# Two of Mamba's depthwise convolutions on VectorE from PSUM, and the attentions' values moved by SyncE and ScalarE

## The chip, the cores and the metric

The kernel runs on the eight cores of one Trainium2 chip. Each core does the same program on its own eight images out of 64. The metric is the device time in microseconds of the slowest core. Lower is better.

## The reference

The reference is a small vision tower in float32. A tokenizer (a strided convolution and a deformable convolution) turns each 96 x 96 image into 36 tokens of 192 channels. Four blocks follow, each added to its input: a Mamba block run in both directions, an attention with a router and a GELU feed-forward, a rotary attention with 12 heads, and a mixture of eight experts with a shared one. A layer norm precedes each.

What the change touches in Mamba is the part between the input projection and the scan:

```python
xz = h @ in_w.T
u, z = jnp.split(xz, 2, axis=-1)                 # 384 channels each
up = jnp.pad(u, ((0, 0), (D_CONV - 1, 0), (0, 0)))
uc = conv_b + sum((conv_w[:, k] * up[:, k:k + Ls, :] for k in range(D_CONV)))   # 4 taps
u = jax.nn.silu(uc)
dbl = u @ xproj_w.T                              # 12 columns of dt, 16 of B, 16 of C
delta = jax.nn.softplus(dt @ dt_w.T + dt_b)
# scan over the tokens, for each of 16 states:
hst = dA * hst + (d_t * u_t)[..., None] * B_t[:, None, :]
```

In both attentions it touches how the values reach the product with the probabilities, `softmax(q k) @ v` with 12 heads of 16 channels and 36 tokens an image.

## The kernel before, in words

Each engine has an instruction stream of its own, written out by hand, and the streams meet at semaphores: `wait_ge(sem, n)` holds an engine's stream until the count is reached, and `.then_inc` counts at the end of an instruction. Nothing is reordered by a planner: the order of the lines is the order of the work on that engine. A core has TOK = 288 tokens (8 images of 36), held in the free dimension; Mamba's 384 channels are three tiles (DT = 3) of 128 partitions. A PSUM bank holds 512 columns.

**Mamba's front** (`mamba`, L871). TensorE projects the three tiles of u into three banks (L1086). VectorE copies tile 0 and tile 2 out of PSUM to `u_pre` (L1326), ScalarE tile 1 (L1192). TensorE convolves tiles 0 and 1, with the four taps as diagonal matrices (`conv`, L1005); VectorE convolves tile 2 from `u_pre` with one scaling and three multiply-adds (`own_conv`, L1317 and L1320). ScalarE applies SiLU to each (L1130), in the order of `SILU_ORDER`, and TensorE accumulates the x projection in the same order (`xproj`, L1014). From its result ScalarE takes the rows of B and C (`rows`, L1143), VectorE those of dt (`dt_rows`, L1266), and TensorE broadcasts the first rows of B and C by matmuls (`first_row`, L1041) between the three products of dt (L1027). ScalarE loads another activation table between the last SiLU and `rows`. TensorE then makes the gates' projection (`gates`, L1047) and the three convolutions of the other direction (`other_conv`, again L1005), which are not needed until the second half of the scans; ScalarE copies these results out (`copy_gates`, L1134; `copy_conv`, L1138) between the decays of the first units.

**The scans.** There are 32 units: 16 states for each direction. For a unit n, ScalarE makes the decays (`decays(n)`, L1186) into one of two PSUM buffers `hs`, GpSimd the products of `du` and the row of B (L1256, four buffers), VectorE the scan (L1299) and the product with the row of C (`times_c`, L1307, into one of two buffers `prod`; in every third unit GpSimd does it, L1242), and TensorE sums the products in `ps_y` with an identity matmul (`total`, L1067). A product may overwrite its buffer once TensorE has summed it (`sum_done`). On TensorE `total(0)` stands behind the gates and the three convolutions. SyncE loads the rows of B and C by DMA.

**The attentions** (`attention`, used twice). There are four pairs of images. The stages of a pair run skewed over steps: scores (L1458, L1459), center on VectorE (L1565, L1569), the exponential on ScalarE (`exps`, L1531), transposition of the probabilities (`turn`, L1484) and ScalarE's copy of them (`copy_p`, L1542), the product with the values (`weigh`, L1499, L1500), normalise on VectorE (L1577, L1581), the transposition back (L1511) and ScalarE's copy (L1550). The values come from PSUM to `vals.plain` by ScalarE in two halves (`copy_values`, L1535), and from there to other partitions in `vals.spread` by DMA: SyncE issues six transfers a half (L1441), one for each of three head groups and two images of a pair. `weigh` waits for the six of its half (`v_in`). In the first attention SyncE also carries the router's scores and the mask (L1796, L1808, L1810); the mask depends on VectorE's `least`, which stands behind the second pair's normalise, and TensorE transposes it at L1748. `warm_up` (L140) issues matmuls whose results nobody reads; five products are ten matmuls in the records.

## Time and profile before

| what | us |
|---|---|
| median of 3 runs | 334.94 |
| lowest and highest run | 333.69, 337.07 |
| the profiled execution's own time | 333.79 |
| its span, slowest core (core 2) | 332.4 |
| spans of the eight cores | 329.1 to 332.4 |
| TensorE busy | 281.9 |
| VectorE busy | 232.2 |
| ScalarE busy | 159.2 |
| GpSimd busy | 108.1 |

The span runs from the first to the last instruction of a core; some 1.4 us of the execution's own time lie around it. Mamba runs from about 87 to 202 us of it, the first attention from about 213 to 240, the second from about 263 to 287. PE is TensorE, DVE VectorE, ACT ScalarE, POOL GpSimd, SP SyncE; a q behind a name means the engine's queue, which for SP is where it issues transfers. What stands in square brackets at the end of a row is the time that the engine sat idle before it and what ended that wait. A granted clock of 1.00 is 2.4 GHz and one of 0.50 is 1.2 GHz.

### The profile page before, as it was taken

How to read it: one execution, taken by the hardware profiler on the slowest of the kernel's cores; microseconds unless marked ns; L12 is line 12 of the kernel's file. 1: busy time of each engine (PE TensorE's matmuls, PEld its weight loads, DVE VectorE, ACT ScalarE, POOL GpSimd, SP SyncE). 2: the span in 40 equal slices, each digit the busy share in tenths (PEclk: the TensorE clock that was granted, in tenths of full speed). 3: DMA queues.
4: the chain of work that ended last, by engine and by line, in shares of the span. 5: the costliest groups of instructions: out<-in, count | busy, mean ns of one | idle time of the engine just before them, and what ended most of it. 6: DMA issues, size and time to landing. Idle time of an engine off the chain costs nothing. (4 is left out here: it accounts for less than half of the span.)

```text
span 332.4 us, 4992 instructions; the slowest of 8 cores (329.1 to 332.4 us)
## 1 busy us (share of the span) xinstructions
PE 281.9 (85%) x1824; PEld 202.2 (61%) x1824; DVE 232.2 (70%) x398; ACT 159.2 (48%) x320; POOL 108.1 (33%) x81
## 2 busy tenths in 40 slices
PE   8998869799698997877755686998898988999997
PEld 7456659598666753443322245777786667777665
DVE  0759999691537699999999975193805776269651
ACT  1859975800168578654444532634261345343120
POOL 1000000000024999959999902530300640000000
PEclk9959979999797699995999999999999999799999
DMA  6835980000004997497996000010000010000000
GB/s 139 202 89 122 215 196 29 26 27 6 2 0 55 200 248 207 87 185 188 179 237 163 0 0 0 2 21 10 1 2 0 0 23 9 0 1 2 0 0 27
DMA packets 19367, 24.11 MB, mean 73 GB/s; under 512 B 6567, under 2 KB 16062, under 8 KB 19216
## 3 DMA queue, kind: packets, MB, share of 16 engines
q1 hardware_dynamic: 19344, 23.81, 31.2%
q8 instruction: 14, 0.23, 0.3%
q14 instruction: 9, 0.07, 0.1%
HBM read 23.00 MB, written 0.33 MB: 70 GB/s over the span
## 5 line engine op out<-in xcount | busy, mean ns | idle before, releaser
L1256 POOL TENSOR_TENSOR mb_bu<-mb_du,mb_b_row 128x864 f32<-128x864 f32 x31 | 61.6, 2021 | 3.9 <-DVE mb_du L1282 3.9
L1067 PE MATMUL mb_ps_y<-mb_prod,ident 128*128 128x512 f32 (+1 forms) x88 | 39.9, 583 | 21.0 <-DVE mb_prod L1307 20.9
L1299 DVE TENSOR_TENSOR_SCAN mb_hs<-mb_hs,mb_bu 128x864 f32<-128x864 f32 x22 | 42.9, 1949 | 3.5 <-ACT mb_hs L1186 3.5
L1067 PEld LDWEIGHTS mb_ps_y<-mb_prod,ident 128*128 128x128 f32 x88 | 16.2, 201 | 43.1 <-DVE mb_prod L1307 30.9
L431 PE MATMUL tok_ring<-tok_wts,tok_stem_pt 120*32 120x432 f32 (+1 forms) x240 | 35.6, 561 | 2.3 <-DVE tok_wts L667 2.3
L432 PE MATMUL tok_ring<-tok_wts,tok_stem_pt 120*32 120x144 f32 (+1 forms) x240 | 33.5, 298 | 0.0
L1186 ACT ACTIVATE mb_hs<-mb_free,mb_a_neg 128x288 f32<-128x288 f32 x48 | 20.1, 472 | 24.0 <-DVE mb_prod L1307 20.9
L798 POOL TENSOR_TENSOR R<-R,mb_x 96x576 f32<-96x576 f32 x1 | 1.4, 1397 | 90.3 <-ACT mb_x L778 90.3
L432 PEld LDWEIGHTS tok_ring<-tok_wts,tok_stem_pt 120*32 120x32 f32 (+1 forms) x240 | 27.3, 115 | 3.0
L667 DVE TENSOR_TENSOR tok_wts<-tok_wts,tok_coords_b 120x2880 f32<-120x2880 f32 (+3 forms) x12 | 25.9, 2158 | 0.4
L1186 ACT ACTIVATE mb_hs<-mb_delta,mb_a_neg 128x288 f32<-128x288 f32 x48 | 21.7, 493 | 8.0 <-DVE mb_prod L1307 6.0
L2097 PE MATMUL exp_ps<-ahead_eln_feat,w_exp_w 96*128 96x288 f32 x96 | 24.7, 411 | 0.2 <-DVE exp_hh L2248 0.2
L542 ACT ACTIVATE tok_wts<-tok_coords_b,tok_pix_xy 120x576 f32<-120x576 f32 x35 | 24.8, 770 | 0.0
L1307 DVE TENSOR_TENSOR mb_prod<-mb_hs,mb_c_row 128x864 f32<-128x864 f32 x22 | 23.3, 1057 | 0.8
L2097 PEld LDWEIGHTS exp_ps<-ahead_eln_feat,w_exp_w 96*128 96x128 f32 x96 | 17.8, 190 | 6.4 <-issue 1.2
L1242 POOL TENSOR_TENSOR mb_prod_p<-mb_kept,mb_c_row 128x864 f32<-128x864 f32 x10 | 20.2, 2021 | 0.3 <-DVE mb_kept L1299 0.2
L1299 DVE TENSOR_TENSOR_SCAN mb_kept<-mb_hs,mb_bu 128x864 f32<-128x864 f32 x10 | 19.5, 1947 | 0.4 <-POOL mb_bu L1256 0.4
L431 PEld LDWEIGHTS tok_ring<-tok_wts,tok_stem_pt 120*32 120x32 f32 (+1 forms) x240 | 15.5, 112 | 3.1 <-DVE tok_wts L667 3.1
L663 DVE TENSOR_SCALAR tok_wts<-tok_wts 120x2880 f32<-120x2880 f32 (+3 forms) x12 | 13.8, 1154 | 4.4 <-ACT tok_wts L542 4.4
L1067 PE MATMUL mb_ps_y<-mb_prod_p,ident 128*128 128x512 f32 (+1 forms) x40 | 16.3, 530 | 0.0
L2176 ACT ACTIVATE exp_h<-exp_ps,w_exp_b 128x288 f32<-128x288 f32 (+1 forms) x14 | 6.2, 496 | 16.9 <-PE exp_ps L2097 16.9
L468 PE MATMUL tok_ps_dcn<-tok_w_dcn,tok_sampled 128*96 128x192 f32 x72 | 12.3, 328 | 0.7 <-ACT tok_sampled L549 0.7
(410 smaller groups left out, 579.0 us busy)
## 6 DMA issues: line engine op xcount, KB each, us to landing
mb_c_row<-bc_scratch SPq DMA_DIRECT2D x31, 144.0 KB, 8.1
mb_b_row<-bc_scratch SPq DMA_DIRECT2D x30, 144.0 KB, 6.4
tok_coords_b<-offset_scratch SPq DMA_DIRECT2D x7, 540.0 KB, 8.6
w_exp_w<-in_e_w SPq DMA_DIRECT2D x6, 384.0 KB
tok_w_dcn<-in_dcn_w SPq DMA_DIRECT2D x1, 1152.0 KB, 9.6
w_mlp_w<-in_ffn_w SPq DMA_DIRECT2D x2, 576.0 KB
tok_patches<-in_patches SPq DMA_DIRECT2D x6, 168.0 KB, 4.7
w_inp_w<-in_in_w SPq DMA_DIRECT2D x1, 576.0 KB
```

The lines of the kernel that those rows point to most:

```text
L431: pe.matmul(out[c * QUAD:(c + 1) * QUAD, 0:MAIN], lhs, w[0:rows, k, 0:MAIN], start=k == 0, stop=k == KT - 1)
L432: last = pe.matmul(out[CHUNKS * QUAD:P, c * REST:(c + 1) * REST], lhs, w[0:rows, k, MAIN:SMP], start=False, stop=k == KT - 1 and c == CHUN ...
L542: last = act.activation(y.rearrange("p (h s) -> p h s", h=2) if n == 0 else y, src, ACT.Abs, bias=pix_xy[:, 1 + k:2 + k])
L663: dve.tensor_scalar(y[:, a:b, :], y[:, a:b, :], 1.0, 1.0, ALU.min, ALU.subtract).then_inc(haty_done, 1)
L667: dve.tensor_tensor(w, w, coords_b[:, n, 1, :].unsqueeze(1).to_broadcast([PT, b - a, SMP]), ALU.mult).then_inc(wts_done, 1)
L1067: last = pe.matmul(ps_y[:, at_cols], ident[:], flat(x)[:, at_cols], start=n == 0, stop=n == UNITS - 1)
L1186: last = act.activation(hs[n % HS_RING][:, k * TOK:(k + 1) * TOK], (delta, delta1)[d][:, k, :], ACT.Exp, scale=a_neg[:, k, s:s + 1])
L1242: pool.tensor_tensor(prod_p[i % 2][:], kept[i % 2][:], c_row[n % ROW_RING][:].unsqueeze(1).to_broadcast([P, DT, TOK]), ALU.mult).then_inc( ...
L1256: pool.tensor_tensor(bu[n % RING][:], du[d][:], b_row[n % ROW_RING][:].unsqueeze(1).to_broadcast([P, DT, TOK]), ALU.mult).then_inc(bu_done, 1)
L1299: dve.tensor_tensor_scan(o, a, x, 0.0, ALU.mult, ALU.add).then_inc(scan_done, 1)
L1307: dve.tensor_tensor(prod[i % 2][:], hs[n % HS_RING][:, 0:YCOLS].rearrange("p (k t) -> p k t", t=TOK), c_row[n % ROW_RING][:].unsqueeze(1). ...
L2097: last = pe.matmul(bank[g][0:rows(q), 0:TOK], lhs, featT[:, h, :], start=h == 0, stop=h == 1)
```

## The change

Mamba: VectorE convolves tiles 0 and 2 itself, straight from the projection's PSUM banks, and copies the two tiles to `u_pre` afterwards (the other direction's convolutions still read them there); TensorE convolves tile 1 alone. The SiLUs and the x projection go in the order 0, 1, 2. The x projection of the first direction goes to the first bank of `ps_y`, as VectorE still reads the bank it had. The gates and the third broadcast row get waits for the later copies. ScalarE's copies of the other direction's convolutions move from units 1 to 3 to units 2 to 4.

Attentions: of the six transfers of a half, SyncE issues the three of the first image of a pair and ScalarE the three of the second. ScalarE issues the first half's behind `copy_values(0)` and the second half's in step 1, behind the exponential of the second pair and the copy of the first pair's probabilities. The warm-up ahead of the first `weigh` has two products and no longer five.

```diff
--- before.py
+++ after.py
@@ -91,7 +91,8 @@
 
 
 POOL_LAG = 3
-SILU_ORDER = (0, 2, 1)
+SILU_ORDER = (0, 1, 2)
+OWN_CONV = (0, 2)
 
 
 
@@ -931,7 +932,7 @@
         conv_banks = halves[0:3]
         free_banks = [free[:, b * BANK:(b + 1) * BANK] for b in range(2)]
         in_banks = [halves[3], *free_banks]
-        x_banks = [halves[3], free_banks[1]]
+        x_banks = [ps_y[:, 0:BANK], free_banks[1]]
         out_banks = [*free_banks, halves[0]]
         DIR1 = 1 + DT
 
@@ -1035,12 +1036,16 @@
             def first_row(n):
 
                 _, bank, row = first_rows[n]
+                if n == 2:
+                    pe.wait_ge(u_copied[0], 1)
                 pe.wait_ge(x_copied, 1)
                 pe.wait_ge(dt_copied, 1)
                 pick = ident[B_ROW:XP, B_ROW + row:B_ROW + row + 1].to_broadcast([XP - B_ROW, P])
                 pe.matmul(bank, pick, dbl[0][B_ROW:XP, :], start=True, stop=True).then_inc(row_mm, 1)
 
             def gates():
+                for k in (1, 2):
+                    pe.wait_ge(u_copied[k], 1)
                 for k in range(DT):
                     for a, b in pieces(k):
                         for h in range(2):
@@ -1087,9 +1092,8 @@
                                      start=h == 0, stop=h == 1)
                 last.then_inc(u_mm, 1)
             pe.wait_ge(diags.ready, 1)
-            for k in range(DT - 1):
-                pe.wait_ge(u_copied[k], 1)
-                conv(0, k, conv_banks[k]).then_inc(conv_mm, 1)
+            pe.wait_ge(u_copied[1], 1)
+            conv(0, 1, conv_banks[1]).then_inc(conv_mm, 1)
             pe.wait_ge(*W.ready)
             xproj(0)
             dt_(0)
@@ -1122,11 +1126,11 @@
         @run_on(nc.scalar)
         def _(act):
             def silu(k):
-                if k == DT - 1:
-                    act.wait_ge(tap_done, KS)
+                if k in OWN_CONV:
+                    act.wait_ge(tap_done, KS * (OWN_CONV.index(k) + 1))
                 else:
-                    act.wait_ge(conv_mm, k + 1)
-                src = u[0][:, k, :] if k == DT - 1 else conv_banks[k][:, 0:TOK]
+                    act.wait_ge(conv_mm, 1)
+                src = u[0][:, k, :] if k in OWN_CONV else conv_banks[k][:, 0:TOK]
                 act.activation(u[0][:, k, :], src, ACT.Silu, bias=conv_b[:, k:k + 1]).then_inc(silu_done, 1)
 
             def copy_gates():
@@ -1212,8 +1216,8 @@
                 decays(n)
                 if n == 0:
                     copy_gates()
-                if 1 <= n <= DT:
-                    copy_conv(n - 1)
+                if 2 <= n < 2 + DT:
+                    copy_conv(n - 2)
                 if n == 6:
 
                     act.wait_ge(item_copied, 1 + DT)
@@ -1309,22 +1313,23 @@
 
             def own_conv(k):
 
-                o, x = by_image(u[0][:, k, :]), by_image(u_pre[:, k, :])
-                dve.wait_ge(u_copied[k], 1)
+                o, x = by_image(u[0][:, k, :]), by_image(in_banks[k][:, 0:TOK])
+                at = KS * OWN_CONV.index(k)
+                dve.wait_ge(u_mm, k + 1)
                 for j in range(KS):
                     to, of, tap = o[:, :, j:POS], x[:, :, 0:POS - j], W["taps"][:, k, KS - 1 - j:KS - j]
                     if j == 0:
                         dve.tensor_scalar(to, of, tap, None, ALU.mult).then_inc(tap_done, 1)
                     else:
-                        dve.wait_ge(tap_done, j)
+                        dve.wait_ge(tap_done, at + j)
                         dve.scalar_tensor_tensor(out=to, in0=of, scalar=tap, in1=to, op0=ALU.mult, op1=ALU.add
                                                  ).then_inc(tap_done, 1)
 
             dve.wait_ge(*W.ready)
-            for k in (0, 2):
-                dve.wait_ge(u_mm, k + 1)
+            for k in OWN_CONV:
+                own_conv(k)
+            for k in OWN_CONV:
                 dve.tensor_copy(u_pre[:, k, :], in_banks[k][:, 0:TOK]).then_inc(u_copied[k], 1)
-            own_conv(DT - 1)
             dt_rows(0)
             dve.wait_ge(a_exp, 1)
             dve.tensor_scalar(a_neg[:], a_log[:], -1.0, None, ALU.mult).then_inc(a_done, 1)
@@ -1428,19 +1433,22 @@
                 wait_all(pool, after["k"][h])
                 mask_keys(pool, h, p, kb_pool)
 
+        def spread_values(queue, half, i):
+
+            queue.wait_ge(v_copied, half + 1)
+            at = 4 * half + i
+            for r in range(H3):
+                queue.dma_start(vals.spread[r * POS:(r + 1) * POS, at:at + 3:2, r].rearrange("t i g x -> t i (g x)"),
+                                vals.plain[i * ROW_B:i * ROW_B + POS, 2 * half:2 * half + 2, r].rearrange(
+                                    "t p g x -> t p (g x)")).then_inc(v_in[half], 16)
+
         @run_on(nc.sync)
         def _(sp):
             sp.wait_ge(vals.set_up, 2)
             for half in range(2):
                 if half == 1 and then_sync:
                     then_sync(sp)
-                sp.wait_ge(v_copied, half + 1)
-                for r in range(H3):
-                    for i in range(2):
-                        at = 4 * half + i
-                        sp.dma_start(vals.spread[r * POS:(r + 1) * POS, at:at + 3:2, r].rearrange("t i g x -> t i (g x)"),
-                                     vals.plain[i * ROW_B:i * ROW_B + POS, 2 * half:2 * half + 2, r].rearrange(
-                                         "t p g x -> t p (g x)")).then_inc(v_in[half], 16)
+                spread_values(sp, half, 0)
 
         @run_on(nc.tensor)
         def _(pe):
@@ -1487,7 +1495,7 @@
 
             def weigh(p, u):
                 if p == 0:
-                    warm_up(pe, c0, ident, 5)
+                    warm_up(pe, c0, ident, 2)
                 pe.wait_ge(v_in[p // 2], 16 * 2 * H3)
                 pe.wait_ge(p_copied, p + 1)
                 if p == 1:
@@ -1550,10 +1558,11 @@
                     last = act.activation(ctxT[0:DH, :, at:at + POS], turned[:, :, top_row:top_row + POS], ACT.Copy)
                 last.then_inc(c_copied, 1)
 
-            act.wait_ge(vals.set_up, 1)
+            act.wait_ge(vals.set_up, 2)
             wait_all(act, after["values"])
             copy_values(0)
-            skewed([exps, copy_p, None, copy_c], [(0, lambda: copy_values(1))])
+            spread_values(act, 0, 1)
+            skewed([exps, copy_p, None, copy_c], [(0, lambda: copy_values(1)), (1, lambda: spread_values(act, 1, 1))])
             tail_act(act)
 
         @run_on(nc.vector)
```

## Rows read from the trace of the kernel before

**Rows 1.** VectorE's timeline ahead of the scans (start us, us, engine, line, ...).

```profile
92.56 0.46 DVE L1326 COPY mb_u_pre<-mb_hs 128x288 f32<-128x288 f32 x1 [1.42 <-PE mb_hs L1086]
94.42 0.46 DVE L1326 COPY mb_u_pre<-mb_free 128x288 f32<-128x288 f32 x1 [1.41 <-PE mb_free L1086]
...
95.32 1.58 DVE L1320 SCALAR_TENSOR_TENSOR mb_u<-mb_u_pre,w_scn_taps,mb_u 128x280 f32<-128x280 f32 x3
99.75 0.45 DVE L1266 COPY mb_dbl<-mb_hs 12x288 f32<-12x288 f32 x1 [2.85 <-PE mb_hs L1014]
```

**Rows 2.** TensorE's timeline, two convolutions of the first direction.

```profile
94.22 3.89 PE L1005 MATMUL mb_hs<-mb_u_pre,diag_taps 128*128 128x288 f32 x16
```

**Rows 3.** ScalarE's timeline, second SiLU and the table load behind the last.

```profile
96.93 0.54 ACT L1130 ACTIVATE mb_u<-mb_u,w_scn_cols 128x288 f32<-128x288 f32 x1
...
98.66 1.28 ACT L1195 ACT_TABLE_LOAD   x1
```

**Rows 4.** Windows: busy us (x instructions) of each engine, then granted clock, DMA.

```profile
103.50:113.00 9.50, 8.52 (x22) 6.16 (x21) 7.27 (x8) 5.58 (x15) 8.54 (x7) 0.50 0.74 124
113.50:117.00 3.50, 3.50 (x16) 2.72 (x15) 2.60 (x2) 2.75 (x7) 3.50 (x3) 1.00 1.08 256
145.00:175.00 30.00, 20.29 (x44) 8.69 (x42) 29.69 (x22) 13.60 (x33) 26.45 (x14) 0.89 0.93 209
```

**Rows 5.** VectorE's timeline, third scan and fourth product.

```profile
114.36 1.97 DVE L1299 TENSOR_TENSOR_SCAN mb_hs<-mb_hs,mb_bu 128x864 f32<-128x864 f32 x1 [2.50 <-ACT mb_hs L1186]
...
119.32 1.06 DVE L1307 TENSOR_TENSOR mb_prod<-mb_hs,mb_c_row 128x864 f32<-128x864 f32 x1
```

**Rows 6.** ScalarE's timeline, first copy of the other direction's convolution.

```profile
112.59 0.50 ACT L1138 ACTIVATE mb_u<-mb_free,w_scn_cols 128x288 f32<-128x288 f32 x1 [2.90 <-PE mb_free L1005]
```

**Rows 7.** TensorE's timeline, other direction's convolutions and the first total.

```profile
108.51 8.27 PE L1005 MATMUL mb_free<-mb_u_pre,diag_taps 128*128 128x288 f32 x24 [0.98 <-ACT mb_z_gate L1134]
116.62 1.61 PE L1067 MATMUL mb_ps_y<-mb_prod,ident 128*128 128x512 f32 x4
```

**Rows 8.** GpSimd's timeline, the products of units 1 to 4.

```profile
106.80 7.92 POOL L1256 TENSOR_TENSOR mb_bu<-mb_du,mb_b_row 128x864 f32<-128x864 f32 x4
```

**Rows 9.** TensorE's timeline, first attention, third weighing and mask.

```profile
226.82 0.26 PE L1499 MATMUL fat_ps_c<-val_spread,fat_probT 108*64 108x51 f32 x1 [1.36 <-DMA val_spread<-val_plain]
...
231.47 0.20 PE L1748 MATMUL fat_ps_t<-ident,ffn_mask_rows 3*96 3x3 f32 x1
```

**Rows 10.** SyncE's timeline, first attention.

```profile
214.98 5.10 SPq L1441 DMA_DIRECT2D val_spread<-val_plain  x6
...
225.95 0.28 SPq L1808 DMA_DIRECT2D mask_scratch<-ffn_marked  x1
228.24 0.24 SPq L1810 DMA_DIRECT2D ffn_mask_rows<-mask_scratch  x1
```

**Rows 11.** SyncE's timeline, second attention.

```profile
265.26 10.20 SPq L1441 DMA_DIRECT2D val_spread<-val_plain  x12
```

**Rows 12.** The chain that ended last, in the second attention (start us, us, what).

```profile
271.85 1.14 PE aat_ps_c L140 x10
...
276.29 0.55 PE aat_ps_p L1484 x4
```

**Rows 13.** Groups by line and shape, VectorE (| busy us, mean ns | idle before).

```profile
L2248 DVE SCALAR_TENSOR_TENSOR exp_hh<-exp_ps,w_exp_b,exp_h 128x288 f32<-128x288 f32 x12 | 5.7, 514 | 5.3 <-PE exp_ps L2097 5.2
...
L758 DVE TENSOR_SCALAR mb_feat<-mln_ps_t,w_mln_gb 96x288 f32<-96x288 f32 x1 | 0.6, 573 | 2.2 <-PE mln_ps_t L789 2.2
```

**Rows 14.** ScalarE's timeline, first attention, first and third exponential.

```profile
217.37 0.56 ACT L1531 ACTIVATE fat_prob<-fat_prob 100x432 f32<-100x432 f32 x1 [1.17 <-DVE fat_prob L1569]
...
222.56 0.56 ACT L1531 ACTIVATE fat_prob<-fat_prob 100x432 f32<-100x432 f32 x1 [2.57 <-DVE fat_prob L1569]
```

**Rows 15.** ScalarE's timeline, second attention, third exponential.

```profile
272.36 0.56 ACT L1531 ACTIVATE aat_prob<-aat_prob 100x432 f32<-100x432 f32 x1 [0.72 <-DVE aat_prob L1569]
```

## The prediction

> **What bounds the kernel now.** I read the chain that ended last, VectorE's timeline through Mamba, ScalarE's and TensorE's beside it, and then the two attentions. All times are from the profiled execution, which took 333.8 us; the median of the three runs shown is 334.94, 1.15 above it.
>
> Ahead of the scans the work is serial. VectorE copies tile 0 when its projection ends (92.56), copies tile 2 at 94.42, convolves it until 96.90, and then waits 2.85 us for the x projection, which it gets at 99.75 [rows 1]. That projection waits for the last SiLU, that of tile 1, because TensorE convolves tiles 0 and 1 one behind the other, 16 matmuls in 3.89 us from 94.22 [rows 2]. The SiLU ends where ScalarE's table load starts, at 98.66; the load takes 1.28 us and so sets the row copy too [rows 3].
>
> In the scans VectorE is the bound: it is busy 29.69 of 30 us in mid-loop [rows 4]. Near the start there is one hole: the third scan waits 2.50 us for its decays [rows 5]. ScalarE computes those behind the copy of the other direction's first convolution, for which it sits idle 2.90 us until 112.59 [rows 6]. The convolutions start at 108.51 at a granted clock of 0.50 (the lower level, 1.2 GHz) and end at 116.78, the last of them at 1.00 (2.4 GHz) [rows 4, 7]. What VectorE gains by the hole's end it can keep: GpSimd's first four products are done at 114.72, far ahead of their scans [rows 8].
>
> In the first attention the second half of the values arrives at 226.82, and TensorE has waited 1.36 us for it [rows 9]. SyncE issues twelve transfers, six in 5.10 us, so 0.85 each [rows 10]. In the second attention twelve take 10.20 us [rows 11], but no wait for them stands in the chain: it goes through the warm-up of 10 matmuls (1.14 us) and the last pair's transposition at 276.29 [rows 12].
>
> **Part 1, the front of Mamba.** VectorE convolves tile 0 from PSUM from 92.5, with no copy ahead. The first tap from PSUM isn't in the trace: it lies between the plain copy from PSUM (0.46) and a scaling with two column operands (0.57) [rows 1, 13]; I take 0.5, between the two. The other three cost as the same form from PSUM, 0.51 [rows 13], about 0.53 with their links. So 2.1 us a tile (2.05 to 2.2): tile 0 until 94.6, tile 2 until 96.7. TensorE convolves tile 1 alone in half of 3.89, until 96.2. ScalarE then takes SiLU 0 behind its first table load, SiLU 1 at 96.25 and SiLU 2 at 96.8 for 0.54 [rows 3]. It ends at 97.35 instead of 98.66: 1.3 us earlier, and the table load, the row copy and the x projection with it. The two copies to u_pre now follow the convolutions, 0.92 us until 97.7; the wait of 2.85 us hides them, and if that cover were gone they would cost up to 0.9. The new waits of the gates and of the third row stand at about 100, when those copies are done: nothing. Part 1 gives 1.3 us.
>
> **Part 2, the copies one unit later.** decays(2) now goes ahead of the copy, so the 2.50 us hole closes. What is late next? The product of the fourth unit, at 119.32 [rows 5], reuses the first buffer and so waits for TensorE's total of unit 0, which is queued behind the three convolutions: it ran at 116.62 for 1.61 us, until 118.23 [rows 7]. It had 1.1 us to spare, no more. Moved 1.3 us earlier it ends at 116.9; if the clock rises where it did (near 113.4) and not 1.3 earlier, at about 117.6. VectorE itself would be there at 119.32 - 1.3 - 2.50 = 115.5. So a new wait of 1.4 to 2.1 us takes the place of most of the hole, and the product starts at 117.3, 2.0 us earlier than before. From there VectorE's rows run as before; the small wait of unit 7 for its table loads stays. **Mamba gives 2.0 us.** Bounds: 3.8 us if the total is never late, and a loss of 2.4 if the clock doesn't come back (both priced below). Moving x_banks costs nothing: ps_y is first written by the row product, behind both readers.
>
> **Part 3, the values by two queues.** SyncE keeps three issues a half and ScalarE gets three. No row shows an issue on ScalarE. The same transfer on SyncE takes 0.85 [rows 10]; the smallest issue there takes 0.24 [rows 10]; ScalarE's might hold nothing at all (0), or twice SyncE's if both make descriptors in one place (1.7). I take 0.85, the same transfer, 2.55 for three.
>
> First attention: the issues stand ahead of the exponentials' table load. 214.98 + 2.55 + 1.28 = 218.8 for the first exponential, which ran at 217.37 [rows 14]. Four pieces of about 0.5 follow (that exponential, the values' second copy, the next exponential, a copy of probabilities), so the second three run from 220.8 to 223.35. Behind them is the third exponential, before at 222.56 [rows 14]: 0.8 us late, and pairs 1 to 3 with it. The second half of the values lands at about 223.35 + 1.3 = 224.65, so it stops binding; the third weighing then follows the fourth transposition, at 226.25 instead of 226.82: 0.57 earlier. But the mask comes through VectorE behind pair 1, 0.8 late: its two transfers were issued at 225.95 and 228.24, 2.3 apart [rows 10]. With as much again it landed at about 230.5, and TensorE used it at 231.47 [rows 9]. Now it lands at 231.3. First attention: 0.2 us gained. The three warm-up products fewer (about 0.65) vanish in the first block's lateness.
>
> Second attention: the second three start behind the first copy of probabilities, at 271.65, end at 274.2, and the third exponential, before at 272.36 [rows 15], is 1.85 late. Before, the third transposition had slack; now it runs at 274.8, its weighing ends at 275.95, and the last transposition starts at 276.7 instead of 276.29 [rows 12]. Second attention: 0.4 us lost, though the warm-up gives 0.65 earlier on.
>
> By the Trainium skill's DMA: Bandwidth & Descriptors, "Issuing engines are not separate DMA queues", a second issuing engine saves only the issuing sequencer's time, usually small beside the transfer. Here six issues take 5.10 us and the last lands about 1.3 behind its issue [rows 9, 10]: the trace has it the other way round.
>
> **Sum:** -2.0 - 0.2 + 0.4 = -1.8. 333.8 - 1.8 = 332.0 for the profiled execution; with the 1.15 between it and the median, **333.1**. A measurement of this kernel can tell about 1% from no change, 3.35 us.
>
> **Rivals.**
> - *ScalarE's issues hold nothing.* For: it mostly sits idle there. Against: SyncE's rows show time held. The third weighing runs at 225.5, and the mask (230.3) limits the first attention's gain to 1.2; the second gains the warm-up, 0.6. -2.0 - 1.2 - 0.6 = -3.8: 331.1. Chance 0.16.
> - *The transfers run one behind the other whoever issues them,* and ScalarE is held little: the values arrive as before. For: all share the same 16 engines. Against: the pitch equals the issue. -2.0 - 0.6 = -2.6: 332.3. Chance 0.05. That is what the rule of the Trainium skill named above would give.
> - *Slower: two queues that make descriptors at once halve each other.* Pitch 1.7: the third exponential waits for six issues, 214.98 + 10.2 + 1.28 + 2.0 = 228.4, in the first attention (5.1 us beyond my forecast), and 278.7 in the second (4.5 beyond). -1.8 + 9.6 = +7.8: 342.7. It decides from a pitch of about 1.3. Against: one transfer of 19 KB in 0.85 us loads nothing. Chance 0.08.
> - *The clock is elsewhere.* It stood at 0.50 for about ten us, through the gates and half the convolutions [rows 4]. If it stays there for all three and the total, these take 11.7 + 3.4 us from 106.6, until 121.7: 2.4 later than the product ran. With the attentions' +0.2, +2.6: 337.5. Chance 0.07. If it never drops, there is no wait, 115.5: -3.8 + 0.2 = -3.6, 331.3. Chance 0.08.
> - *The change does not do what it says* (own convolution from PSUM far dearer, table load reordered ahead of the issues): no different sum, 0.02.
>
> **Numbers.** My forecast has 0.54. The range 330.0 to 336.0 takes in the first two rivals, the undropped clock and the spread of 1 to 2 us of the median; outside stay the slow pitch, the clock that stays, and 0.05 of tails. Faster by over 1% (below 331.6): 0.10 from the first rival, 0.06 from the undropped clock, 0.08 from my case: 0.24. Slower: 0.08 and 0.01: 0.09. Within 1%: 0.67.
>
> **What would show it.** x projection read 1.3 us earlier after Mamba's start; third scan without a wait; a wait of 1.4 to 2.1 us ahead of the fourth product, ended by TensorE's total; the first exponential of each attention behind three issues and a table load; no wait for values at the third weighing; the last transposition of the second attention slightly later. Wrong would be: issues on ScalarE at a pitch far from 0.85, a fourth product without a wait, or the mask far from 231.

## The result, and the profile after

The changed kernel takes 330.72 us, median of 4 runs (330.20 to 332.95), against 335.34 for the kernel before in the same measurement (4 runs, 333.69 to 337.07): a ratio of 0.9863, 95% interval 0.9819 to 0.9907. The prediction's 333.1 was 2.4 us too high; its range held the time, but the case that it gave most of the chance to, within 1%, is most likely not the one that came. The profiled execution took 331.05 us, 0.33 over the median.

The list of cores (span, mean granted clock), three of its eight lines:

```profile
core 1: 329.7 us, clock 0.952
core 2: 326.4 us, clock 0.962
core 3: 323.3 us, clock 0.973
```

Core 1 is now the slowest, core 3 6.4 us faster, with the same work on each. So a core that lost little to its clock shows best what the edits did. Core 2 is one: behind Mamba its clock falls in neither attention, and it is read beside core 2 of before. Each time below is from one event to the next of VectorE or TensorE. The last two columns are means over all eight cores.

| stretch | core 2 before | core 2 after | mean before | mean after |
|---|---|---|---|---|
| norm's output to x projection read | 9.19 | 7.51 | 9.19 | 7.52 |
| to the first scan | 7.19 | 7.46 | 7.20 | 7.45 |
| to the fourth unit's product | 12.38 | 9.89 | 12.33 | 9.97 |
| to Mamba's output | 78.45 | 78.44 | 78.44 | 78.75 |
| first attention: queries copied to mask copied | 18.83 | 18.11 | 19.54 | 20.11 |
| second attention: last rotation to first statistics | 17.33 | 16.67 | 17.63 | 16.67 |
| from there to the experts' first gate | 12.71 | 11.21 | 11.77 | 11.21 |
| whole, to the last instruction of VectorE | 330.42 | 324.31 | 329.14 | 324.93 |

On core 2 Mamba gives 3.9 us, the second attention 0.7, and **the first attention gives 0.7 on core 2 and loses 0.6 in the mean**. In the second attention the mean gains more than core 2, as on some cores of before the third weighing waited for the values there too (0.55 us on core 1). The last but one row is a stretch at the lower clock that three cores of before had (3.4 us long) and none of after. The 78.75 is core 1 alone: 80.93 us, with two waits of VectorE of 1.5 us ahead of the products at 119.18 and 128.50, and a stretch at 0.50 from 121 to 124 us. No other core of the changed kernel has them (one core of a later experiment has one such wait, of 1.2 us); it is left open.

**Mamba's front.** VectorE's timeline, core 2, start us, duration, and at the row's end the idle time and what ended it; the last row is ScalarE's:

```profile
93.25 0.52 DVE L1322 TENSOR_SCALAR mb_u<-mb_hs,w_scn_taps 128x288 f32<-128x288 f32 x1 [1.43 <-PE mb_hs L1091]
93.80 1.57 DVE L1325 SCALAR_TENSOR_TENSOR mb_u<-mb_hs,w_scn_taps,mb_u 128x280 f32<-128x280 f32 x3
98.76 0.45 DVE L1270 COPY mb_dbl<-mb_ps_y 12x288 f32<-12x288 f32 x1 [0.63 <-PE mb_ps_y L1015]
...
97.99 1.28 ACT L1199 ACT_TABLE_LOAD   x1
```

The tap from PSUM takes 0.52, three multiply-adds 1.57: 2.1 us a tile as worked out. The table load stands 6.74 us behind the norm's output (91.25); [rows 3] put it 8.10 behind it (90.56).

**The scans.** VectorE, core 2, from the first scan to the fourth product, and TensorE's convolutions and `total(0)` beside it:

```profile
106.22 1.97 DVE L1303 TENSOR_TENSOR_SCAN mb_hs<-mb_hs,mb_bu 128x864 f32<-128x864 f32 x1 [0.97 <-ACT mb_hs L1190]
...
111.06 1.94 DVE L1303 TENSOR_TENSOR_SCAN mb_hs<-mb_hs,mb_bu 128x864 f32<-128x864 f32 x1
...
116.11 1.06 DVE L1311 TENSOR_TENSOR mb_prod<-mb_hs,mb_c_row 128x864 f32<-128x864 f32 x1
...
106.99 7.54 PE L1006 MATMUL mb_free<-mb_u_pre,diag_taps 128*128 128x288 f32 x24 [2.19 <-ACT mb_z_gate L1138]
114.36 1.61 PE L1072 MATMUL mb_ps_y<-mb_prod,ident 128*128 128x512 f32 x4
```

The third scan (111.06) has no idle time in brackets at the end of its row: the hole of [rows 5] (the third scan's wait of 2.50 us) is closed. The fourth product starts at 116.11, some 0.15 us behind the end of `total(0)` at 115.97 and as much behind its own scan: the two now meet, and the forecast wait of 1.4 to 2.1 us is not there. The windows say why (columns: stretch and length, busy time and instructions of each engine, granted clock, share of the DMA engines, GB/s):

```profile
103.00:106.00 3.00, 1.80 (x10) 1.24 (x9) 2.18 (x4) 2.53 (x7) 2.22 (x3) 1.00 0.63 78
107.00:111.00 4.00, 4.00 (x10) 3.00 (x11) 3.97 (x3) 2.69 (x7) 4.00 (x3) 0.57 0.40 135
111.00:116.00 5.00, 5.00 (x21) 3.66 (x20) 4.93 (x4) 3.85 (x9) 5.00 (x4) 1.00 1.04 257
```

Before, the clock was at 0.50 for about ten us, from 103.2 on [rows 4]; now it is at 1.00 through the gates, falls behind TensorE's idle time of 2.19 us, and is back 3.4 us later.

**The first attention.** ScalarE with its queue (ACTq), core 2, and then TensorE:

```profile
211.73 3.06 ACTq L1441 DMA_DIRECT2D val_spread<-val_plain  x3
214.82 1.28 ACT L1539 ACT_TABLE_LOAD   x1 [3.12 <-issue]
216.12 0.56 ACT L1539 ACTIVATE fat_prob<-fat_prob 100x432 f32<-100x432 f32 x1
...
217.33 0.79 ACTq L1441 DMA_DIRECT2D val_spread<-val_plain  x1
217.41 0.49 ACT L1550 ACTIVATE fat_probT<-fat_ps_p 108x400 f32<-108x400 f32 x1
218.15 1.61 ACTq L1441 DMA_DIRECT2D val_spread<-val_plain  x2
219.81 0.56 ACT L1539 ACTIVATE fat_prob<-fat_prob 100x432 f32<-100x432 f32 x1 [1.91 <-DVE fat_prob L1578]
...
221.79 0.56 ACT L1539 ACTIVATE fat_prob<-fat_prob 100x432 f32<-100x432 f32 x1 [1.03 <-DVE fat_prob L1578]
...
222.41 0.55 PE L1492 MATMUL fat_ps_p<-ident,fat_prob 100*108 100x100 f32 x4
222.89 0.26 PE L1507 MATMUL fat_ps_c<-val_spread,fat_probT 108*64 108x51 f32 x1
...
227.54 0.20 PE L1757 MATMUL fat_ps_t<-ident,ffn_mask_rows 3*96 3x3 f32 x1
```

A block is three issues that follow one another in ScalarE's stream. An issue there takes 0.79 to 0.82 us, about as on SyncE, and holds ScalarE back. The exponential behind the second block (219.81) is put down to VectorE, which was done at 219.47, but it starts when the block's issues end (218.15 + 1.61 = 219.76). The next one (221.79) does wait for VectorE. The third weighing (222.89) no longer waits for the values as in [rows 9]; it follows the fourth pair's transposition at once. The mask's transposition (227.54) has no idle time ahead of it, and neither had that of [rows 9].

**The same place on core 1**, TensorE's timeline and two windows:

```profile
215.90 0.56 PE L1492 MATMUL fat_ps_p<-ident,fat_prob 100*108 100x100 f32 x4 [1.73 <-ACT fat_prob L1539]
...
214.00:216.00 2.00, 0.27 (x4) 0.10 (x2) 1.95 (x5) 1.99 (x3) 0.00 (x0) 1.00 0.11 21
216.00:218.00 2.00, 2.00 (x12) 1.08 (x12) 1.35 (x5) 1.07 (x3) 0.46 (x1) 0.58 0.06 12
```

The first exponential is late behind three issues, so TensorE sits idle for 1.73 us; behind that idle time the clock falls, and on core 1 it stays at 0.50 until 227. The stretch then takes 22.25 us. TensorE has this idle time (1.72 to 1.87) on all eight cores; on cores 0, 1, 4, 6 and 7 the clock falls (21.0 to 22.3 us), on 2, 3 and 5 it doesn't (18.0 to 18.1).

### The profile page after: what moved, and what is told of

Same layout as the page of the kernel before. It is cut to its first block and busy times, and to the rows that moved or that the text cites. A ratio compares the mean times of both kernels' runs of the same rounds, so it can differ in the third digit from the quotient of the medians.

```text
span 329.7 us, 4957 instructions; the slowest of 8 cores (323.3 to 329.7 us)
## 1 busy us (share of the span) xinstructions
PE 276.4 (84%) x1804; PEld 196.7 (60%) x1804; DVE 234.3 (71%) x402; ACT 159.3 (48%) x320; POOL 108.0 (33%) x81
## 5 line engine op out<-in xcount | busy, mean ns | idle before, releaser
L1303 DVE TENSOR_TENSOR_SCAN mb_kept<-mb_hs,mb_bu 128x864 f32<-128x864 f32 x10 | 19.5, 1946 | 0.0
L2257 DVE SCALAR_TENSOR_TENSOR exp_hh<-exp_ps,w_exp_b,exp_h 128x288 f32<-128x288 f32 (+1 forms) x14 | 6.6, 513 | 8.9 <-PE exp_ps L2106 8.9
```

The costliest lines, as they stand in the source:

```text
L1303: dve.tensor_tensor_scan(o, a, x, 0.0, ALU.mult, ALU.add).then_inc(scan_done, 1)
```

## The experiments

Many cores of the chips on which these ran stood at a granted clock of 0.81 from before the scans to about 215 us, broken only by stretches at 0.50, and so did cores that ran Mamba as before. It costs 8 to 12 us of span (320.9 to 324.8 against 332.5 to 333.2 on the cores of act2nd_b below) and is no part of the change, but Mamba's stretches differ under it. So a number is given "whole" (a core whose clock is 1.00 but for stretches at 0.50) or "at 0.81" where that matters. "Mamba's start" is from the norm's output to the fourth product: 28.76 us before and 24.86 after on core 2.

**1. The two parts apart.** `m_all` has Mamba's edits of the diff above and the attentions of before, `a_all` the attentions' edits and Mamba of before.

> Mamba's two edits alone (own convolutions from PSUM, copies one unit later); the attentions and their warm-up are those of before. Theory A (Mamba carries most of the gain because the late product no longer waits for TensorE's total): the stretch from the layer norm's output to the fourth unit's product is 24.9 us as in the changed kernel, against 28.8, so 3.9 us gained there, and the time is 3 to 4 us below before. Theory B (the total still bounds, as I predicted, and the changed kernel's value was luck of the clock): 26.8 us on most cores and a time about 2 us below before.

> The attentions' edit alone (three transfers of a half from each queue, two warm-up products instead of five) on Mamba as before. Theory A: ScalarE's three issues take 2.5 us ahead of its table load, the first exponential of the first attention comes about 2 us later, TensorE idles there and its clock falls to 0.50 in the first attention on some cores, each of which loses about 3 us between its queries' copy and its mask (21.1 against 18.0 us); cores without the fall gain 0.8 there, and every core gains 0.7 or more in the second attention. The time lies between 1.5 below and 1.5 above before. Theory B (the fall belongs to where Mamba ends in time, not to this edit): no core shows 21 us, and the time is 1.5 to 3 us below before.

m_all: 340.88 us against 341.24, ratio 0.9998 (0.9946 to 1.0050). Whole (four cores): 7.52, and 9.86 to 9.90 to the fourth product, as in the changed kernel. At 0.81 (four cores) the fourth product waits 2.1 to 2.7 us for the total. On three of them its stretch is 12.73 and Mamba's start 29.02, against the 29.67 of a_all at 0.81: 0.65 us gained instead of 3.9. On the fourth Mamba's start is 28.16. Core 2 is one of the three, VectorE and a window:

```profile
122.11 1.06 DVE L1311 TENSOR_TENSOR mb_prod<-mb_hs,mb_c_row 128x864 f32<-128x864 f32 x1 [2.68 <-PE mb_ps_y L1072]
...
104.00:114.00 10.00, 9.02 (x27) 6.25 (x24) 8.48 (x11) 8.23 (x21) 7.10 (x6) 0.55 0.42 87
```

The clock stands at 0.50 there from about 105.5 to 115.5 us, ten us long, where the whole cores have 3.4.

a_all: 339.75, ratio 0.9963 (0.9927 to 0.9999); first attention 17.96 to 18.12 on six cores, 19.70 and 22.29 on two whose clock fell in it; second 16.66 to 16.68. Read by stretches, the gains of the change are all in these two parts; in the whole time neither is clear on this chip, as the slowest cores are those at 0.81. **Whether Mamba's part gives 3.9 or 0.65 depends on the clock that the core has there.**

**2. Mamba's two edits apart.** `m_own` has the front alone (with `SILU_ORDER`, `OWN_CONV` and the bank of the x projection), `m_later` the later copies alone:

```diff
-                if 1 <= n <= DT:
-                    copy_conv(n - 1)
+                if 2 <= n < 2 + DT:
+                    copy_conv(n - 2)
```

> Only VectorE's own convolutions from PSUM, the copies where they were. Theory A: the x projection is read 1.7 us earlier after the layer norm, and the stretch at 0.50 behind it becomes about 3.4 us long instead of 10.2, so that the gates and the first convolution end earlier and the hole ahead of the third scan shrinks from 2.5 to about 1.6 us: 2.3 us gained up to the fourth product. Theory B (the clock's fall has nothing to do with the front): 1.4 us gained, the hole stays 2.5.

> Only the copies of the other direction's convolutions one unit later; the front of Mamba is that of before. Theory A (as in my prediction, the fourth product waits for TensorE's total, which a ten-microsecond stretch at 0.50 makes late): the hole of 2.50 us closes, but a wait of about 1.4 us stands ahead of the fourth product, so it starts 1.1 us earlier than before. Theory B (the shorter stretch at 0.50 in the changed kernel comes from this edit): no wait, 2.5 us earlier.

m_own: 341.05, ratio 0.9988 (0.9935 to 1.0042). Whole (cores 0 and 1) Mamba's start is 2.5 us shorter: 1.67 at the x projection, of which 0.26 is lost again before the first scan, and 1.1 because the hole is 1.38 instead of 2.50. At 0.81 the hole stays (2.1 to 2.5), and the start is 29.36 on five cores, 0.3 shorter than in a_all. VectorE and TensorE, core 1:

```profile
109.10 1.97 DVE L1303 TENSOR_TENSOR_SCAN mb_hs<-mb_hs,mb_bu 128x864 f32<-128x864 f32 x1 [1.38 <-ACT mb_hs L1190]
...
103.57 7.54 PE L1006 MATMUL mb_free<-mb_u_pre,diag_taps 128*128 128x288 f32 x24 [2.19 <-ACT mb_z_gate L1138]
```

The idle 2.19 and the convolutions' 7.54 are those of the changed kernel: with the front alone the stretch at 0.50 is already 3.4 us and not 10.2. m_later (350.08, 4 runs) had all its cores at 0.81: a wait of 1.10 to 1.33 for the total on seven of them. That left its main question open, so it ran again:

> The copies one unit later and nothing else of the change, again, since the run of it so far had no core whose clock was whole through Mamba. Theory A (it is the length of the stretch at 0.50 that makes the total late): with the long stretch of 10.2 us and the clock otherwise whole, the fourth product waits 1.0 to 1.8 us for the total and its stretch is 11.2 to 11.6 us instead of 12.34, so the copies alone bring 0.8 to 1.1 us. Rival B (the total is late only where the clock alternates): the wait is under 0.3 us and the stretch is 9.9 us.

341.98 us (3 runs). Core 2 was whole, and had the long stretch at 0.50. VectorE's timeline, and two windows of it:

```profile
115.87 1.95 DVE L1299 TENSOR_TENSOR_SCAN mb_hs<-mb_hs,mb_bu 128x864 f32<-128x864 f32 x1
119.22 1.06 DVE L1307 TENSOR_TENSOR mb_prod<-mb_hs,mb_c_row 128x864 f32<-128x864 f32 x1 [1.40 <-PE mb_ps_y L1067]
...
103.00:108.00 5.00, 5.00 (x15) 4.18 (x16) 3.89 (x8) 4.38 (x13) 2.69 (x4) 0.56 0.41 107
108.00:113.00 5.00, 4.02 (x9) 2.41 (x9) 4.76 (x4) 3.41 (x7) 5.00 (x3) 0.50 0.80 214
```

The hole of 2.50 is gone and **a wait of 1.40 for the total stands in its place** (1.69 on core 3, also whole); Mamba's start is 27.81, 0.95 shorter. That is the mechanism of the prediction. The profiles of all kernels with the copies one unit later (best apart) show that its size goes with the time at 0.50 between the gates and the total, and with the level around it:

| front and clock | time at 0.50 | wait for the total | cores |
|---|---|---|---|
| new front, whole | 3.4 | 0 to 0.16 | 28 |
| old front, whole | 10.2 | 1.40 and 1.69 | 2 |
| old front, at 0.81 | none | 0 | 2 |
| old front, at 0.81 | 3.4 | 1.10 to 1.33 | 11 |
| old front, at 0.81 | 13.6 | 3.15 | 1 |
| new front, at 0.81 | 3.4 | 1.15 | 1 |
| new front, at 0.81 | twice 3.4 | 2.08 and 2.13 | 2 |
| new front, at 0.81 | 10.2 | 2.07 to 2.91 | 33 |

Whole, the new front takes the long stretch away (10.2 to 3.4); **at 0.81 it mostly does the opposite** (3.4 to 10.2), and that goes with the small gain there. Which of the front's edits does it, and why the clock of before falls at 103 where TensorE was busy 3.46 of the 4 us ahead, was not separated.

**3. The attention's edits apart.** `w5` is the changed kernel with the old warm-up; `sp2` is the changed kernel with all transfers on SyncE and the warm-up of 2.

```diff
w5
-                    warm_up(pe, c0, ident, 2)
+                    warm_up(pe, c0, ident, 5)
sp2
-            spread_values(act, 0, 1)
-            skewed([exps, copy_p, None, copy_c], [(0, lambda: copy_values(1)), (1, lambda: spread_values(act, 1, 1))])
+            skewed([exps, copy_p, None, copy_c], [(0, lambda: copy_values(1))])
```

> The changed kernel with the five warm-up products of before. Theory A (in the second attention the three products more, about 0.65 us, stand in the chain ahead of the first weighing): second attention 17.2 to 17.3 us; first attention 18.0 to 18.6, and a fall of the clock in it on fewer cores than the five of eight seen. Theory B (ScalarE's second block of issues hides the warm-up): 16.67 and 18.0 us as in the changed kernel.

> Mamba as in the changed kernel, all transfers by SyncE as before, but two warm-up products instead of five. Theory A (what the second queue gives is the second half's earlier arrival, and in the first attention also the mask's write, which no longer stands behind the value transfers): first attention 18.8 us as before, with the wait for values at the third weighing back and 2.2 us or so between the mask's two transfers; second attention 16.7 to 17.3 us. Theory B (the gain of the attentions is the shorter warm-up alone): 18.0 and 16.7 us, as with two queues.

w5: 341.02 (4 runs); second attention 17.33 to 17.34, that of core 2 of before; first 18.63 where the clock didn't fall. sp2: 341.75, ratio 1.0001 (0.9913 to 1.0090); 16.90 to 16.99 and 19.2 to 19.5. In the second attention the three products fewer thus give the whole 0.66, and the two queues 0.3 over the one, once the warm-up is short. In the first the products give 0.66 beside two queues (18.63 to 17.97), the queues 1.25 (19.22 to 17.97). Some 0.4 of the 1.25 are not the queues' own. With all issues on SyncE, the kernels with Mamba's new front (m_all, m_own, sp2) took 19.2 to 19.5 on cores whose clock didn't fall and waited 1.75 us or more for the values; those with the old front (before, m_later) took 18.8 to 19.0 and waited 1.35 to 1.54, though SyncE issued at the same times. Why isn't known.

**4. ScalarE's two blocks apart.** In `act1st` ScalarE issues the first half's three only, in `act2nd` the second half's three only; SyncE issues the other nine.

```diff
act1st
                 spread_values(sp, half, 0)
+                if half == 1:
+                    spread_values(sp, half, 1)
...
-            skewed([exps, copy_p, None, copy_c], [(0, lambda: copy_values(1)), (1, lambda: spread_values(act, 1, 1))])
+            skewed([exps, copy_p, None, copy_c], [(0, lambda: copy_values(1))])
act2nd
                 spread_values(sp, half, 0)
+                if half == 0:
+                    spread_values(sp, half, 1)
...
             copy_values(0)
-            spread_values(act, 0, 1)
```

> The changed kernel, but ScalarE issues only the first half's three transfers; SyncE issues three of the first half and all six of the second. Theory A (ScalarE's second block of issues delays the third exponential, and that is in the chain of the second attention; the values of the second half would be in time from SyncE alone): in the second attention the third exponential comes 0.7 us earlier, the stretch from the last rotary product to the next norm's statistics is about 16.0 us against 16.67, and in the first attention the copy of the queries to the mask takes 18.0 or a little less. Theory B (the second half's arrival binds again, as before the change): the third weighing waits for the transfers, and both stretches are equal to the changed kernel's or longer (16.7 to 17.3, 18.0 to 18.8).

> The changed kernel, but ScalarE issues only the second half's three transfers; SyncE issues all six of the first half. Theory A (the first block delays the first exponentials of both attentions, but no more than 0.5 us of that reaches the end): first attention 17.5 to 18.0 us, second 16.67 as in the changed kernel, since its second block is what stands in the chain. Theory B (the first block's delay lets TensorE idle and so brings the clock's fall in the first attention, which five of the changed kernel's eight cores showed): no core with an undisturbed clock shows 21 us here.

act1st: 340.44 (6 runs); first attention 18.36 to 18.49 without a fall of the clock, 19.7 to 22.3 with one or at 0.81; second 16.66 to 16.71 where 16.0 was expected, a miss: the third exponential comes 0.8 us earlier without the block, but the fourth, which VectorE and TensorE lead up to, comes no earlier. act2nd: 336.82, **ratio 0.9876 (0.9814 to 0.9939)**; first attention 17.39 to 17.55 on all eight cores, second 16.66 to 16.70. It ran again beside the changed kernel:

> The changed kernel itself once more, so that the two kernels that follow can be compared with it on one chip. Theory A (the two gains stand whatever the chip): 0.985 to 0.99 of the kernel before on cores whose clock is whole through Mamba; from the norm's output to the fourth unit's product 24.9 us there (7.52 + 7.45 + 9.9). Rival B (the part in Mamba depends on the clock): on cores whose clock alternates through Mamba the fourth product waits 2.1 to 2.9 us for TensorE's total, its stretch is 12.7 us instead of 9.9, and the ratio is 0.99 to 1.0. Both: from the first attention's query copy to its mask output 18.0 us on cores without a stretch at 0.50 there, 21 to 22 on cores with one; second attention 16.7.

> The changed kernel with ScalarE issuing only its three transfers of the second half, again, so that the two edits in Mamba of the kernel called best can be told from this one on one chip. Theory A (ScalarE's first three issues delay the first exponential and nothing gains by them, as SyncE's transfers of the first half are in before they are needed): first attention 17.4 to 17.6 us instead of 18.0 on cores without a stretch at 0.50, second as the changed kernel 16.7; 0.5 to 0.6 us under the changed kernel, and more where this kernel also has no stretch at 0.50 in the first attention. Rival B (the gain seen so far was the chip's): equal to the changed kernel within 0.3 us, and stretches at 0.50 in the first attention on some of its cores.

The changed kernel took 341.16 us there (8 runs, from 329.88 to 343.51), the kernel before 340.47 (17), act2nd_b 335.89 (5). Its runs spread so widely with the cores at 0.81 that these medians compare only roughly; the stretches of the cores say more. Its six whole cores repeat the table above to 0.13 us, its two at 0.81 have the wait of 2.34 for the total, and the clock falls in the first attention on five of eight cores again. act2nd_b takes 17.39 to 17.40 there on all eight. TensorE, ScalarE, SyncE and a window, core 0:

```profile
214.05 0.55 PE L1494 MATMUL fat_ps_p<-ident,fat_prob 100*108 100x100 f32 x4
...
213.42 0.56 ACT L1541 ACTIVATE fat_prob<-fat_prob 100x432 f32<-100x432 f32 x1 [1.17 <-DVE fat_prob L1579]
...
211.03 5.09 SPq L1441 DMA_DIRECT2D val_spread<-val_plain  x6
...
214.00:216.00 2.00, 1.77 (x17) 1.15 (x16) 1.93 (x6) 1.41 (x3) 0.00 (x0) 1.00 0.10 22
```

With the table load ahead of any issue the exponential is in time, TensorE goes on at 214.05 with no idle time, and the clock stays. TensorE's longest idle time in the first attention is 0.83 us. Over all profiles (cores whose clock fell in the first attention after a stretch at 1.00):

| kernel | idle time of TensorE there | cores |
|---|---|---|
| changed kernel, both runs | 1.7 to 1.9, for the first exponential | 10 of 16 |
| w5 | the same | 6 of 8 |
| a_all | the same | 2 of 8 |
| act1st | the same; on two more cores 1.0 to 1.1, at 0.81, and one of these fell too | 3 of 8 |
| before, m_later, m_later_b | 1.35 to 1.54, for the values (two cores of m_later_b: under 0.9, at 0.81) | 6 of 24 |
| m_all, m_own, sp2 | 1.75 to 2.1, for the values | 9 of 24 |
| act2nd, act2nd_b, best | 0.78 to 0.83 | 0 of 24 |

A long idle time makes the fall possible, not certain; on which cores it comes, these runs don't say.

**5. A version meant to be better still.** `best` is act2nd and two edits in Mamba against the wait at 0.81:

```diff
-            for k in range(DT):
-                other_conv(k)
+            other_conv(0)
+            other_conv(1)
+            total(0)
+            other_conv(2)
...
-                if 2 <= n < 2 + DT:
-                    copy_conv(n - 2)
+                if n in (2, 3, 5):
+                    copy_conv((2, 3, 5).index(n))
```

> The changed kernel with three edits: ScalarE issues only its three transfers of the second half (SyncE six of the first and three of the second), TensorE's total of tile 0 stands ahead of the third of the other direction's convolutions, and the third copy of ScalarE comes at unit 5 instead of 4. Theory B (the fourth product waits for the total wherever the clock is low): the wait goes on the cores whose clock alternates through Mamba, the stretch from the first scan to the fourth product falls there from 12.7 to between 10.0 and 10.7 us, and stays at 9.8 to 9.9 where the clock is whole; first attention 17.4 to 17.6, second 16.7; so 1.5 to 3 us under the changed kernel. Rival C (the third copy, now at unit 5, becomes late itself, as the third convolution ends after the total): a new wait of 1 to 2 us shows one or two units later, of VectorE for ScalarE, and the stretch from the first scan to the end of the last unit is as long as before; then best is within 0.5 us of the second run of the kernel that only has the edit in the attention.

338.72 us (14 runs), ratio 0.9933 (0.9886 to 0.9980), all its profiled cores at 0.81. VectorE, core 2:

```profile
119.67 1.06 DVE L1313 TENSOR_TENSOR mb_prod<-mb_hs,mb_c_row 128x864 f32<-128x864 f32 x1 [0.21 <-PE mb_ps_y L1072]
...
125.61 1.06 DVE L1313 TENSOR_TENSOR mb_prod<-mb_hs,mb_c_row 128x864 f32<-128x864 f32 x1 [1.17 <-PE mb_ps_y L1072]
```

The wait of 2.1 to 2.6 us at the fourth product shrinks to 0.21 (its stretch 10.47 instead of 12.73), and 1.17 of it comes back at the sixth unit's, whose buffer waits for the next total, now behind the third convolution. The net is 1.45 us on every core. Then the clock falls behind the second attention on three of eight cores, for 10.2 us, and the stretch to the experts' gate takes 16.06 instead of 11.21. The slowest cores lose there more than best gained. That best's edits bring this fall isn't shown: it also came on two cores of sp2 and one each of w5, m_later and m_later_b, and on none of 32 of the changed kernel and act2nd. By the medians **act2nd is the best kernel that ran**: 335.89 us on the chip on which the changed kernel took 341.16 and best 338.72.

## Why the prediction was right or wrong

**Part 1, 1.3 us: right in kind, 0.4 too small.** The last SiLU was forecast 6.79 us behind the norm's output and came at 6.74. But the x projection is read 0.77 behind it, where [rows 3, 1] have 1.09. Before, its six matmuls ran in one piece behind the convolutions, from 98.04 on, so TensorE's queue bound it too; now two of the three tiles are done when the last SiLU comes. The way to the first scan then takes 0.26 longer (the negation of the decay rates now waits 0.78 for ScalarE). At the first scan the front has given 1.4 us, close to the 1.3.

**Part 2, a new wait of 1.4 to 2.1 us: this step failed, by its size.** The wait was 0.15. The sum carried the convolutions over at their old durations with the old stretch at 0.50 (10.2 us); with the new front it lasts 3.4, the gates take 3.41 us instead of 5.46, and the total ends in time. The rival in which the clock never drops came nearest: it gave 3.8 us for Mamba, and 3.9 were measured. Its condition did not come, though: the clock did drop, but for a shorter time. With the copies alone the step's size holds too (1.40 and 1.69), and at 0.81 the wait is longer than forecast on most cores (2.1 to 2.9).

**Part 3, the pitch: right, but for a block's first issue.** 0.85 was taken for an issue on ScalarE, 0.79 to 0.82 measured; the first attention's first block took 3.06 instead of 2.55, as its first issue is longer (1.27 to 1.42 where it stands alone in the traces). The rivals fall: issues that hold nothing, two queues that halve each other, and transfers that come as before whoever issues them, for the wait of 1.36 us for the values [rows 9] is gone. The last of these is what the Trainium skill's DMA: Bandwidth & Descriptors, "Issuing engines are not separate DMA queues", would give: it calls the sequencer's time to initiate a transfer usually small beside the transfer. Here that time is the larger part (5.1 us for six issues), so the measurement decides.

**Part 3, first attention, -0.2: wrong by its limit.** Counted from the queries' copy, the fourth exponential is 0.74 later than before, and 0.8 was forecast. That agreement is luck. The prediction had the lateness from the second block, through the third exponential, but that one is late by 0.3 to 0.5 only; act2nd, with the second block alone, has the fourth as early as before (11.37), and act1st, with the first alone, has it 0.6 late (11.97). It is the first block that makes it late. The third weighing comes 0.73 earlier, 0.57 was forecast. But the prediction then let the mask's landing set the end. It did not: the mask's transposition at 231.47 in [rows 9] has no idle time ahead, it stands behind the merge's matmuls, and these moved with the weighing. The mask's two transfers are also issued closer together now, 1.31 apart (223.23 and 224.54) instead of 2.29 [rows 10]. That comes with Mamba's new front and not with the values: it is 2.2 to 2.5 in all kernels with the old front, a_all among them, and 1.3 to 1.8 in all with the new one. How isn't known. And the three warm-up products, costed at nothing here, are worth 0.66 (w5).

**Part 3, what no step held:** TensorE's idle time of 1.7 us for the late first exponential, and behind it the lower clock, on five of eight cores, 3.0 to 4.3 us each. The prediction looked for the clock only in Mamba. The experiments with one block each show the cause of the idle time: with the first block on ScalarE it is there (act1st), without it it is gone (act2nd), and with it the fall. On such a core act2nd's order is worth 3.6 us or more (21.03 to 17.39).

**Part 3, second attention, +0.4: wrong in sign.** The second block was put behind the first copy of probabilities. It starts with the second exponential, for ScalarE's queue goes on while the engine still computes. The chain that ended last, core 1:

```profile
270.21 0.56 ACT aat_prob L1539
270.77 0.24 ACTq L1441
271.01 0.16 ACT aat_probT L1550
271.16 0.67 ACTq L1441
271.83 0.03 issue
271.86 0.79 ACTq L1441
272.65 0.05 issue
272.70 0.57 ACT aat_prob L1539
```

The third exponential is late by 0.8 instead of 1.85, and the fourth comes 0.7 earlier than before. The warm-up's 0.66, rightly priced, is then left over whole: the stretch is 0.66 shorter. The issues are now in the chain, 1.70 us of it, but to take them out gives nothing (act1st: 16.7 too), as another way to the fourth exponential is as long.

**The sum.** -1.8 forecast; by the same terms core 2 gave -3.9 - 0.7 - 0.7 = -5.3, and 1.5 more from a stretch at 0.50 that it had only before. The medians moved by 4.6. That the range held the time is in part luck: the terms were 3.5 us too small, and what brought the slowest cores back towards the forecast is the lower clock in the first attention, 3.0 to 4.3 us on five of eight cores, which the prediction didn't have.

## What to carry to other kernels

A duration of TensorE can't be carried over a change in the same stretch without asking what its clock will do there: find the idle time ahead of each stretch at 0.50, and ask whether the change makes it longer or puts a new one in. The same edit can shorten such a stretch on one core and lengthen it on another that runs at 0.81, so read the gain at both. Issues of transfers belong behind the work that another engine waits for, or on an engine that nobody waits for; here 3 us of them ahead of one exponential cost up to 4.9 us (22.25 against 17.39). A row with no idle time in front is bound by what stands ahead of it on its engine, not by its operand.

## What the runs showed of the hardware

A transfer of 19 KB holds the issuing queue 0.79 to 0.82 us on ScalarE and 0.82 to 0.88 on SyncE; ScalarE's first one in the first attention took 1.27 to 1.42, its first one in the second 0.82. Issues on ScalarE run beside the instructions ahead of them in its stream (one starts at 217.33, in an exponential of 216.96 to 217.51, with a copy still to come) but hold back the instruction behind them. TensorE's clock took two shapes with the same program: 1.00 or 0.81 from before the scans to 215 us, each broken by stretches of 3.4, 6.8 or 10.2 us (once 13.6) at 0.50. Both stood side by side on one die: in m_all cores 0 and 1 were at 1.00 in Mamba, cores 2 and 3 at 0.81.
